# A graph layer with attention over 200,000 edges: fewer TensorE signals in the edge loop, a list buffer in the end of the sums, and the first index copy ahead of the clear

## The chip, the cores and the metric

One core of a Trainium2 chip runs the whole program. The metric is the device time in microseconds (us) of one execution; less is better. TensorE is called PE here, VectorE DVE, ScalarE ACT, GpSimd POOL, and SyncE SP.

## What is computed

12,500 nodes with 256 features, 200,000 edges sorted by their target. A graph attention layer (4 heads of 64), a linear attention block over all nodes (8 heads of 32), and a feed-forward block on the better half of the nodes are added to `x`. The change touches the first two:

```
xn = layernorm(x)
xp = (xn @ W).reshape(n, 4, 64);  a_src, a_dst = sums of xp * att_src, xp * att_dst
alpha = leaky_relu(a_src[src] + a_dst[dst], 0.2)          # self loops added to the edges
w = softmax of alpha over the edges of one target
agg[d] = sum over edges (s, d) of w * xp[s];   gnn = elu(agg + bias)
k, v = layernorm per head of xn @ w_qkv;  kv = k^T v / n;  mix = f(q @ kv + xn) + xn
out = x + gnn + mix, then x + ffn(layernorm(x)) for the better half
```

## The kernel before

**Pass over x.** 49 pairs of tiles of 128 nodes are normalized, turned and projected (`turn`, `project`, `table_rows`). DVE adds a bias to the two projected tiles and SP stores them to the table `tab_d` in DRAM. Beside it the edge lists of each node are cut out, the nodes are sorted by their number of edges into 98 blocks of 128, and POOL scatters each node's list (up to 40 sources) and terms to `rows_d`.

**Start of the edge loop.** SP loads the lists from `rows_d` into a buffer `stg` (in the slot 1 half of the gather buffer `G`) in six groups, `FLAT`. ACT copies each block's list into one flat row of indices `sidxF`, where a block's list overwrites the unused end of the one before it (L1847), and counts the groups on `flat_done`. DVE clears the accumulator `acc` (L1593), then copies the indices of a chunk to `sidx` (`stage`, L1543), and POOL gathers.

**Edge loop.** 51 chunks of 32 edge tiles. A tile is 128 edges, one for each node of a block; two tiles are an item, so a chunk has 16 items. Per chunk:
- POOL: 32 indirect DMAs, one a tile (L1226), into one of two slots of `G`. Before every fourth it waits until PE has read those items two chunks earlier (`oe_used`).
- DVE: waits for the rows (`rows_in`), copies the indices of chunk c+2, computes the softmax terms (`weigh`), ACT takes the exponent, DVE scales the rows in eight groups of four tiles (`scale_group`, L1639) and rescales the running block (`rescale`, L1647). Two groups are scaled first. Then the loop over the items: before each even item one more group is scaled, and each item gets an addition of PE's sum to `acc` (`add_sum`, L1655).
- PE: sums the two tiles of an item by matmuls with the identity into one of two PSUM banks (`sum_item`, L2012). Item i needs the bank of item i-2, so it waits for the addition of that item (`sum_added`).
- SP: stores finished blocks after the sixteenth addition.

The loop carries the second block's work along. In chunks 0 to 21 (mode `kv`) PE makes two key/value products (`kv_product`, L1993), each for a pair of node tiles and in two output tiles. DVE adds the bias (`add_bias`, L1556), ACT squares, DVE reduces (L1562) and normalizes (L1573), and PE adds the pair into the running k^T v (`kv_sums`, L2001). SP loads the input of the second product only after it has finished the previous chunk's stores. Chunks 22 and 23 (`fold0`, `fold1`) prepare weights, chunks 24 to 48 (`mix`) apply them to two pairs each (`mix_up`, `mix_down`, L2030, and the addition L1660), and the last two have the edges alone. Five pairs of the products come ahead of the loop (`first_kv`).

The order of work on each engine is that of the code; engines wait for each other only by the named counters.

Of the kernel before, what the change touches and what calls it, by code (L numbers as in the profile page):

```python
# [12 lines left out]
P = 128  # L13
CT = 32
IT = 2
# [22 lines left out]
def gps_kernel(nc, n_nodes, n_edges, x, src, dst, Wg, att_src, att_dst, g_bias, w_qkv, b_qkv, kln_g, kln_b,  # L38
# [39 lines left out]
    DUMMY = float(NPAD)  # L78
    assert NB == 2 * NP and NP % 2 == 1 and NQ % 2 == 1 and n_edges <= EP and NB % GB == 0 and NB > FLAT[-2]
# [4 lines left out]
    with ctx:  # L84
# [86 lines left out]
        stg = Gf[:, CT * ROW:CT * ROW + NB * W].rearrange("p (b w) -> p b w", w=W)  # L171
# [25 lines left out]
        node_in, flat_done, flat_step = sem("node_in"), sem("flat_done"), sem("flat_step")  # L197
# [835 lines left out]
        def _(sp):  # L1033
# [53 lines left out]
            for q in range(1, NKA + 1):  # L1087
                sp.wait_ge(kv_mm, 2 * q)
                load_xt(q)
            sp.wait_ge(row_out, 16 * NB)  # L1090
# [5 lines left out]
            for q in range(NKA + 1, NK0 + 1):  # L1096
                sp.wait_ge(kv_mm, 2 * q)
                load_xt(q)
# [23 lines left out]
            def keep_sums(c, s, u, mode, following=0):  # L1122

                for j in range({"kv": 2, "kv_last": 1}.get(mode, 0)):
                    settled(sp, kv_mm, 4 * c + 2 * (NK0 + j) + 2)
                    load_xt(2 * c + (NK0 + j + 1))
                if mode == "fold0":
                    sp.wait_ge(kv_acc, NP + 1)
                    landed()
                    load_mix(sp)  # L1130
                    load_turned(0, 0)
                    load_turned(1, 1)
                for m, k in pairs_in(c, mode)[0:following]:
                    settled(sp, m_up, m + 1)
                    load_turned(m + 2, k)
                settled(sp, sum_added, IC * c + IC + NSB)
                landed()
                lo = sp.value_load(itab[0:1, ds(ST0 + 2 * c, 1)], min_val=0, max_val=NB + 1)
                hi = sp.value_load(itab[0:1, ds(ST0 + 2 * c + 1, 1)], min_val=1, max_val=NB + 2)
                with sp.Fori(lo, hi) as b:  # L1140
                    b = nc.s_assert_within(b, 0, NB + 1, skip_runtime_bounds_check_because="block tables hold no other values")
                    store_block(b)
                if mode == "fold1":
                    sp.wait_ge(mw_pe, 3)
                    load_raw(0, 0)
                    load_raw(1, 1)
                for m, k in pairs_in(c, mode):
                    settled(sp, mix_ready, m + 3)
                    sp.dma_start(mix_d[ds(m, 1)].rearrange("a p n -> p (a n)"), xm[:, k].rearrange("p t n -> p (t n)")).then_inc(mix_out[k], 16)
                for m, k in pairs_in(c, mode)[0:following]:  # L1150
                    settled(sp, mix_out[k], 16 * (c - MIX0) + 16)
                    load_raw(m + 2, k)
# [40 lines left out]
        def _(pool):  # L1193
# [24 lines left out]
            def gather(c, s, wait_free):  # L1218
                pool.wait_ge(sidx_ready, c + 1)
                pool.sem_inc(pace, 1)  # L1220
                for t in range(CT):
                    if wait_free and t % 4 == 0:

                        pool.wait_ge(oe_used, IC * (c - 2) + t // IT + 2)
                        pool.sem_inc(pace, 1)
# [6 lines left out]
            pool.wait_ge(flat_done, len(FLAT) - 1)  # L1232
# [32 lines left out]
        def _(dve):  # L1265
# [95 lines left out]
            def table_rows(q):  # L1361
                if q >= 4:
                    dve.wait_ge(tab_out[q % 4], 16 * (q // 4))
                    dve.wait_ge(row_ready, q - 3)
                for t in (0, 1):
                    dve.wait_ge(xp_ready, 2 * q + t + 1)
# [184 lines left out]
            def add_bias(q, s, held):  # L1551

                dve.wait_ge(kv_acc, held)
                for t in (0, 1):
                    dve.wait_ge(kv_mm, 2 * q + t + 1)
# [37 lines left out]
            v.memset(accf, 0.0)  # L1593
            dve.wait_ge(row_out, 16 * NB)
            v.memset(G[:, 0, :, TR:ROW], 0.0)
            dve.wait_ge(flat_done, 1)
            stage(0, 0)
            dve.wait_ge(flat_done, 2)
            stage(1, 1)
            first_kv(NKA, NK0)  # L1600
            dve.wait_ge(flat_done, len(FLAT) - 1)
            lk(v.memset(G[:, 1, :, TR:ROW], 0.0))
# [48 lines left out]
            def add_sum(c, i, b):  # L1651
                dve.wait_ge(sum_added, IC * c + i + NSB)
                dve.wait_ge(oe_used, IC * c + i + 1)
# [8 lines left out]
            def edge_step(c, s, u, mode):  # L1662
# [10 lines left out]
                dve.wait_ge(flat_done, len(FLAT) - 1)  # L1673
                stage(c + 2, s)
# [7 lines left out]
                scale_group(gm, 1)  # L1682
                rescale(c, at[0])
# [95 lines left out]
        def _(act):  # L1779
# [62 lines left out]
            for g, (lo, hi) in enumerate(zip(FLAT, FLAT[1:])):  # L1842
# [5 lines left out]
                act.sem_inc(flat_done, 1)  # L1848

# [7 lines left out]
            act.wait_ge(node_in, 16)  # L1857
            act.sem_inc(pace, 1)
            node_terms(0, 0)
            first_kv(NKA, NK0)  # L1860
# [49 lines left out]
        def _(pe):  # L1910
# [48 lines left out]
            def project(q, s):  # L1959
                pe.wait_ge(xt_ready, q + 1)  # L1960
                for t in (0, 1):
                    for k in (0, 1):
                        last = te.matmul(bank[4 + 2 * s + t][:, 0:ROW], xt[:, q % 4, k, t * P:t * P + P], wcat[:, k, :], start=(k == 0), stop=(k == 1))  # L1963
                    last.then_inc(xp_ready, 1)
# [22 lines left out]
            def kv_product(q):  # L1987
                pe.wait_ge(xtk_in, 16 * q + 16)
                for t in (0, 1):
# [4 lines left out]
                    last.then_inc(kv_mm, 1)  # L1994

            def kv_sums(q, s):
# [8 lines left out]
                last.then_inc(kv_acc, 1)  # L2005

            def sum_item(c, s, i):
# [5 lines left out]
                last.then_inc(oe_used, 1)  # L2013

            def mix_up(m, k, c):
# [5 lines left out]
                last.then_inc(m_up, 1)  # L2021

            def mix_down(m, k):
# [7 lines left out]
                last.then_inc(m_down, 1)  # L2031

            def edge_pe(c, s, u, mode):
# [3 lines left out]
                if mode == "kv" or mode == "fold0":  # L2037
                    kv_sums(q - 2, 0)
                    kv_sums(q - 1, 1)
# [4 lines left out]
                for m, k in pairs_in(c, mode):  # L2044
                    mix_up(m, k, c)
# [8 lines left out]
                for m, k in pairs_in(c, mode):  # L2054
                    mix_down(m, k)
# [44 lines left out]
```

## Time and profile before

| | |
|---|---|
| runs | 3208.62, 3212.45, 3213.40 us; median 3212.45 |
| profiled execution | 3211.02 us, of which the span from the first to the last instruction is 3209.2 |
| mean granted clock of PE | 0.821 |
| busy | PE 69%, DVE 60%, POOL 66%, ACT 26% |
| edge loop | from about 370 to 2,446 us |

A busy share is a mean over stages with different limits. A row of the order of time gives a start, a duration, engine, line, operation, what it writes and reads, how many, and in brackets the engine's idle time before it and what ended that.

### The profile page before, as it was taken

The numbers are of one execution on the slowest core, as the hardware profiler recorded it, in microseconds if no ns is written. First come the engines' busy times: TensorE is split into PE (matmuls) and PEld (weight loads), VectorE is DVE, ScalarE is ACT, GpSimd is POOL, SyncE is SP. The second block draws the span as 40 slices with busy tenths as digits, with TensorE's granted clock in tenths as the row PEclk, the third lists the DMA queues.
The fourth block names the chain that finished last, engine by engine and source line by source line (L and its number), as shares of the span: only waits on it lengthen the run. The fifth ranks groups of instructions, "written<-read, shape, count | busy, mean of one in ns | idle before, by whom it ended". The sixth has DMA issues, their size and how long they took to land.

```text
span 3209.2 us, 38810 instructions
## 1 busy us (share of the span) xinstructions
PE 2199.2 (69%) x8271; PEld 1533.6 (48%) x8271; DVE 1930.6 (60%) x4916; ACT 840.7 (26%) x2245; POOL 2103.3 (66%) x2189
## 2 busy tenths in 40 slices
PE   4547367777777777687677677667652555269998
PEld 3335145555555555454455455445431111158887
DVE  7995457777777777765555555555553777742222
ACT  2224221111111111111111111111110999322221
POOL 4727577777777777777777777777772777144343
PEclk7669678888888888898888888888876677679999
DMA  5537554444444444455555555555542788211111
GB/s 171 151 109 235 90 121 122 125 124 126 125 123 125 125 125 127 130 146 152 152 152 153 153 152 153 153 152 154 151 132 72 216 246 246 90 30 57 52 57 45
DMA packets 259970, 426.68 MB, mean 133 GB/s; under 512 B 73682, under 2 KB 165748, under 8 KB 259764
## 3 DMA queue, kind: packets, MB, share of 16 engines
q0 software_dynamic: 96592, 260.07, 31.1%
q1 hardware_dynamic: 163300, 165.80, 16.4%
q14 instruction: 57, 0.47, 0.0%
q8 instruction: 21, 0.34, 0.0%
HBM read 337.21 MB, written 88.48 MB: 133 GB/s over the span
## 4 chain that ended last, share of the span: by engine, by line
PE 28%; POOL 21%; issue 17%; DVE 15%; ACT 8%; DMA 6%; DVEq 2%; SPq 2%; ACTq 1%; POOLq 0%
POOL G L1226 15%; PE bank L2012 12%; PE bank L910 5%; PE bank L919 5%; PE bank L1993 4%; DVE G L1639 3%; DMA G<-tab_d,sidx 3%; POOL rows_d L1210 3%; POOL G L1203 2%; DMA shared<-xnT_d 2%; DVE acc L1655 2%; DVE bank L1562 2%; ACT L625 2%; ACT G L633 1%; ACT G L635 1%
## 5 line engine op out<-in xcount | busy, mean ns | idle before, releaser
L1226 POOL DMA_INDIRECT G<-tab_d,sidx x1632 | 1545.3, 947 | 526.0 <-issue 470.9
L2012 PE MATMUL bank<-G,ident 128*128 128x264 f32 x3264 | 923.9, 438 | 458.2 <-DVE G L1639 412.3
L2012 PEld LDWEIGHTS bank<-G,ident 128*128 128x128 f32 x3264 | 662.2, 214 | 729.2 <-issue 422.4
L1639 DVE TENSOR_TENSOR G<-G,bank 128x1024 f32<-128x1024 f32 x408 | 491.6, 1215 | 1.8
L1655 DVE TENSOR_TENSOR acc<-acc,bank 128x264 f32 x816 | 348.2, 427 | 184.3 <-PE bank L2012 156.9
L1993 PE MATMUL bank<-kvw,shared 128*128 128x512 f32 x392 | 238.6, 765 | 103.2 <-DMA shared<-xnT_d 78.7
L1881 ACT ACTIVATE bank<-work 128x196 f32<-128x196 f32 x51 | 17.2, 338 | 939.4 <-DVE work L1626 939.4
L1963 PE MATMUL bank<-G,acc 128*128 128x264 f32 x392 | 134.1, 500 | 97.4 <-DVE acc L1367 75.1
L1993 PEld LDWEIGHTS bank<-kvw,shared 128*128 128x128 f32 x392 | 94.9, 251 | 214.2 <-issue 204.6
L608 PE MATMUL bank<-G,ident 128*128 128x512 f32 x98 | 83.0, 942 | 156.4 <-POOL G L590 156.4
L883 POOL DMA_INDIRECT out<-G,acc x49 | 48.8, 996 | 192.0 <-DVEq L998 182.5
L910 PE MATMUL bank<-G 128*128 128x256 f32 (+1 forms) x800 | 174.6, 377 | 0.0
L919 PE MATMUL bank<-G 128*128 128x256 f32 x784 | 173.1, 379 | 0.0
L1556 DVE TENSOR_TENSOR shared<-bank,bkv 128x512 f32<-128x512 f32 x98 | 65.4, 689 | 178.5 <-PE bank L1993 136.8
L919 PEld LDWEIGHTS bank<-G 128*128 128x128 f32 x784 | 148.9, 190 | 20.2
L910 PEld LDWEIGHTS bank<-G 128*128 128x128 f32 x800 | 148.7, 191 | 19.0
L992 DVE TENSOR_TENSOR G<-bank,G 128x512 f32<-128x512 f32 (+1 forms) x25 | 17.0, 681 | 233.6 <-PE bank L919 233.6
L1963 PEld LDWEIGHTS bank<-G,acc 128*128 128x128 f32 x392 | 91.4, 245 | 127.3 <-DVE acc L1367 102.6
L958 ACT ACTIVATE G<-bank,G 128x256 f32<-128x256 f32 (+1 forms) x200 | 83.0, 466 | 252.6 <-PE bank L910 252.6
L1210 POOL DMA_INDIRECT rows_d<-G,pos_i x98 | 95.2, 972 | 82.1 <-DVE pos_i L1450 52.5
L1203 POOL DMA_INDIRECT G<-pair_d,acc x98 | 99.9, 1019 | 65.6 <-issue 29.3
L1826 ACT ACTIVATE bank<-shared 128x512 f32<-128x512 f32 x98 | 57.0, 597 | 307.3 <-DVEq L1563 159.7
(398 smaller groups left out, 3188.4 us busy)
## 6 DMA issues: line engine op xcount, KB each, us to landing
G<-tab_d,sidx POOLq DMA_INDIRECT x1632
acc<-x_in SPq DMA_DIRECT2D x98, 256.0 KB, 4.2
shared<-xnT_d SPq DMA_DIRECT2D x98, 256.0 KB, 3.9
accP_d<-acc SPq DMA_DIRECT2D x100, 132.0 KB
tab_d<-acc SPq DMA_DIRECT2D x49, 260.0 KB, 3.3
xnT_d<-acc SPq DMA_DIRECT2D x49, 256.0 KB, 2.1
mix_d<-acc SPq DMA_DIRECT2D x49, 256.0 KB, 2.6
G<-mix_d SPq DMA_DIRECT2D x49, 256.0 KB, 3.8
```

What stands on the lines that cost most here:

```text
L608: te.matmul(sbank[s][:, :], ident[:, :], t1[:, s].rearrange("p t n -> p (t n)"), start=True, stop=False)
L910: last = te.matmul(bank[j][:, (f % 2) * D:(f % 2) * D + n], w1f[:, k, f * P:f * P + P], zt[:, s, k, 0:n], start=(k == 0), stop=(k == 1))
L919: last = te.matmul(bank[5 + s][:, t * D:t * D + D], hf[:, s, f, t * P:t * P + P], w2f[:, f, :], start=(f == 0), stop=(f == FC - 1))
L958: last = a.activation(hf[:, s, f, 0:n], bank[j][:, (f % 2) * D:(f % 2) * D + n], ACT.Gelu_apprx_tanh, bias=b1f[:, f:f + 1])
L1203: g.indirect_dma_start(out=win[:, k % 3, b].rearrange("p w k -> p (w k)"), out_offset=None, in_=pair_d, in_offset=bass.IndirectOffsetOnAxi ...
L1210: g.indirect_dma_start(out=rows_d, out_offset=bass.IndirectOffsetOnAxis(ap=pos_i[:, b:b + 1], axis=0), in_=rowN[:, b, :], in_offset=None). ...
L1226: g.indirect_dma_start(out=G[:, s, t, 0:TR], out_offset=None, in_=tab_d, in_offset=bass.IndirectOffsetOnAxis(ap=sidx[:, s, t:t + 1], axis= ...
L1639: v.tensor_tensor(gm[:, q4], gm[:, q4], W1[:, q4][:, :, :, None].to_broadcast([P, 4, HG, CG]), ALU.mult).then_inc(g_ready, 1)
L1655: v.tensor_tensor(a, a, bank[1 + i % NSB][:, 0:ROW], ALU.add).then_inc(sum_added, 1)
L1963: last = te.matmul(bank[4 + 2 * s + t][:, 0:ROW], xt[:, q % 4, k, t * P:t * P + P], wcat[:, k, :], start=(k == 0), stop=(k == 1))
L1993: last = te.matmul(pbank[t][:, :], xtk[:, k, t * P:t * P + P], kvw[:, k, :], start=(k == 0), stop=(k == 1))
L2012: last = te.matmul(bank[1 + i % NSB][:, 0:ROW], ident[:, :], G[:, s, i * IT + k, :], start=(k == 0), stop=(k == IT - 1))
```

## The change

- PE tells after every second item of the edge sums, once for the two tiles of a key/value product, once for two column-sum steps, once for two blocks of the mix part, and once for both projected tiles in the pass over x. The waits on the other side follow, and DVE waits at the even item for both.
- The list buffer `stg` lies in the last 15 blocks of the accumulator instead of in slot 1 of `G`. So the second gather no longer waits for all lists. SP waits for two early stores out of that region (`dummy_out`, `pair_out`) ahead of the list loads.
- DVE's first index copy comes ahead of the clear, which leaves out the 15 blocks; ACT zeroes these after the last list (`late_zero`).
- ACT does the squares and roots of `first_kv` between the list groups instead of behind them all.
- In every chunk the copy of the indices for chunk c+2 comes after two scalings instead of ahead of `weigh`.

The core of the diff (a line of dots leaves lines out; `mix_up` is changed as `mix_down` is, and further waits follow the new counts):

```diff
@@
-        stg = Gf[:, CT * ROW:CT * ROW + NB * W].rearrange("p (b w) -> p b w", w=W)
+        LATE = NB + 2 - -(-NB * W // ROW)
+        stg = accf[:, LATE * ROW:LATE * ROW + NB * W].rearrange("p (b w) -> p b w", w=W)
@@ SP
             for q in range(1, NKA + 1):
-                sp.wait_ge(kv_mm, 2 * q)
+                sp.wait_ge(kv_mm, q)
                 load_xt(q)
+            sp.wait_ge(dummy_out, 16)
+            sp.wait_ge(pair_out, 32)
             sp.wait_ge(row_out, 16 * NB)
...
-                    settled(sp, kv_mm, 4 * c + 2 * (NK0 + j) + 2)
+                    settled(sp, kv_mm, 2 * c + (NK0 + j + 1))
@@ POOL
-                        pool.wait_ge(oe_used, IC * (c - 2) + t // IT + 2)
+                        pool.wait_ge(oe_used, IC // 2 * (c - 2) + t // 4 + 1)
...
             gather(0, 0, False)
-            pool.wait_ge(flat_done, len(FLAT) - 1)
             gather(1, 1, False)
@@ DVE
+                dve.wait_ge(xp_ready, q + 1)
                 for t in (0, 1):
-                    dve.wait_ge(xp_ready, 2 * q + t + 1)
...
                 dve.wait_ge(kv_acc, held)
+                dve.wait_ge(kv_mm, q + 1)
                 for t in (0, 1):
-                    dve.wait_ge(kv_mm, 2 * q + t + 1)
...
-            v.memset(accf, 0.0)
             dve.wait_ge(row_out, 16 * NB)
             v.memset(G[:, 0, :, TR:ROW], 0.0)
+            v.memset(G[:, 1, :, TR:ROW], 0.0)
             dve.wait_ge(flat_done, 1)
             stage(0, 0)
+            v.memset(accf[:, 0:LATE * ROW], 0.0)
             dve.wait_ge(flat_done, 2)
             stage(1, 1)
             first_kv(NKA, NK0)
-            dve.wait_ge(flat_done, len(FLAT) - 1)
-            lk(v.memset(G[:, 1, :, TR:ROW], 0.0))
...
                 dve.wait_ge(sum_added, IC * c + i + NSB)
-                dve.wait_ge(oe_used, IC * c + i + 1)
+                if i % 2 == 0:
+                    dve.wait_ge(oe_used, IC // 2 * c + i // 2 + 1)
...
-                dve.wait_ge(flat_done, len(FLAT) - 1)
-                stage(c + 2, s)
                 weigh(c, s, ck)
...
                 scale_group(gm, 0)
                 scale_group(gm, 1)
+                dve.wait_ge(flat_done, len(FLAT) - 1)
+                stage(c + 2, s)
+                dve.wait_ge(late_zero, 1)
                 rescale(c, at[0])
@@ ACT
+            spread_lists(0)
+            spread_lists(1)
...
-            act.wait_ge(node_in, 16)
-            act.sem_inc(pace, 1)
-            node_terms(0, 0)
-            first_kv(NKA, NK0)
+            for g in range(2, len(FLAT) - 1):
+                if g < NK0:
+                    square(g, slot(g))
+                    root(g, rs[:, slot(g)])
+                spread_lists(g)
+                if g == 3:
+                    act.wait_ge(node_in, 16)
+                    act.sem_inc(pace, 1)
+                    node_terms(0, 0)
+            late = accf[:, LATE * ROW:].rearrange("p (k n) -> p k n", n=ROW // 3)
+            a.copy(late, zb[:, None, 0:ROW // 3].to_broadcast([P, (NB + 2 - LATE) * 3, ROW // 3])).then_inc(late_zero, 1)
@@ PE
-                    last.then_inc(xp_ready, 1)
+                last.then_inc(xp_ready, 1)
...
-                    last.then_inc(kv_mm, 1)
+                last.then_inc(kv_mm, 1)
-
-            def kv_sums(q, s):
+            def kv_sums(q, s, signal=1):
...
-                last.then_inc(kv_acc, 1)
+                if signal:
+                    last.then_inc(kv_acc, signal)
...
-                last.then_inc(oe_used, 1)
+                if i % 2:
+                    last.then_inc(oe_used, 1)
...
-                last.then_inc(m_down, 1)
+                if signal:
+                    last.then_inc(m_down, signal)
+
+            def told(mode, k):
+
+                return 1 if mode == "mix_last" else 2 * k
...
-                    kv_sums(q - 2, 0)
-                    kv_sums(q - 1, 1)
+                    kv_sums(q - 2, 0, 0)
+                    kv_sums(q - 1, 1, 2)
...
-                    mix_down(m, k)
+                    mix_down(m, k, told(mode, k))
```

How rows move. DVE in a product chunk, from the last scaling ahead of the items to the second addition, before (`bank1` and `bank2` hold the sums of even and odd items):

```order
L1639 TENSOR_TENSOR G<-G,bank6 128x4x256 [waits vfac]
L1653 REGISTER_ALU [waits sum_added]
L1655 TENSOR_TENSOR acc<-acc,bank1 128x264 [waits oe_used]
L1652 REGISTER_ALU
L1655 ISA [waits oe_used,sum_added]
L1655 TENSOR_TENSOR acc<-acc,bank2 128x264
```

and of the change:

```order
L1641 TENSOR_TENSOR G<-G,bank6 128x4x256 [waits vfac]
L1658 TENSOR_TENSOR acc<-acc,bank1 128x264 [waits oe_used,sum_added]
L1654 REGISTER_ALU
L1658 ISA [waits sum_added]
L1658 TENSOR_TENSOR acc<-acc,bank2 128x264
```

The wait for PE (`oe_used`) has gone from the odd addition, and the even one's now stands for both items.

DVE at the start of the loop, before:

```order
L1593 MEMSET acc 128x26400 [waits tab_out2,xt_out2,xt_out1,tab_out3,tab_out1,xt_out3,xt_out0,tab_out0]
L1595 MEMSET G 128x32x4 [waits row_out]
L1543 CAST sidx<-sidxF 128x32 [waits flat_done] x2
L1556 TENSOR_TENSOR shared<-bank7,bkv 128x2x256 [waits kv_mm,kv_acc]
L1556 TENSOR_TENSOR shared<-bank3,bkv 128x2x256 [waits kv_mm]
```

and of the change:

```order
L1597 MEMSET G 128x32x4 [waits xt_out2,tab_out2,tab_out3,xt_out1,xt_out3,tab_out1,row_out,xt_out0,tab_out0]
L1598 MEMSET G 128x32x4
L1546 CAST sidx<-sidxF 128x32 [waits flat_done]
L1601 MEMSET acc 128x22440
L1546 CAST sidx<-sidxF 128x32 [waits flat_done]
L1559 TENSOR_TENSOR shared<-bank7,bkv 128x2x256 [waits kv_mm,kv_acc]
```

The long clear has moved between the two index copies.

ACT between list groups 2 and 3 in the change (before, the copies of one group, now L1854, follow those of another with nothing but the loads L1850 between):

```order
L1830 ACTIVATE bank0<-shared 128x512 [waits flat_step,kv_var,kv_biased]
L1830 ACTIVATE bank4<-shared 128x512 [waits kv_var,kv_biased]
L1834 ACTIVATE bank6<-bank6 128x32 [waits kv_var]
L1850 TENSOR_LOAD itab
L1850 ISA x32
```

The squares and the root of a product now stand ahead of the group's loads.

## Rows read from the trace of the kernel before

**Rows 1.** The page: the costliest group (count | busy us, mean ns | idle before).
```profile
L1226 POOL DMA_INDIRECT G<-tab_d,sidx x1632 | 1545.3, 947 | 526.0 <-issue 470.9
```

**Rows 2.** One line's instructions, L1226: duration ns min/median/max, first and last start.
```profile
L1226 POOL DMA_INDIRECT G<-tab_d,sidx x1632: 942/946/1175, 370.5 to 2415.0; - x182
```

**Rows 3.** The waits: us in total, times, longest.
```profile
DVE sidx L1543 <- DMA G<-tab_d,sidx: 185.4, 26, 16.3
...
POOL G L1226 <- PE bank L2012: 28.9, 85, 1.5
```

**Rows 4.** DVE in order of time: the rescaling of chunks 0 and 21.
```profile
447.19 0.41 DVE L1647 TENSOR_TENSOR acc<-acc,bank 128x256 f32 x1
...
1290.95 0.42 DVE L1647 TENSOR_TENSOR acc<-acc,bank 128x256 f32 x1
```

**Rows 5.** DVE in order of time: product chunk 15, and the next one's first bias.
```profile
1040.78 0.69 DVE L1556 TENSOR_TENSOR shared<-bank,bkv 128x512 f32<-128x512 f32 x1 [4.25 <-PE bank L1993]
1043.47 0.69 DVE L1556 TENSOR_TENSOR shared<-bank,bkv 128x512 f32<-128x512 f32 x1 [1.99 <-PE bank L1993]
...
1050.13 0.42 DVE L1655 TENSOR_TENSOR acc<-acc,bank 128x264 f32 x1
1051.66 0.43 DVE L1655 TENSOR_TENSOR acc<-acc,bank 128x264 f32 x1 [1.11 <-PE bank L2012]
...
1055.66 0.99 DVE L1655 TENSOR_TENSOR acc<-acc,bank 128x264 f32 x2
1056.57 1.21 DVE L1639 TENSOR_TENSOR G<-G,bank 128x1024 f32<-128x1024 f32 x1
...
1058.40 0.43 DVE L1655 TENSOR_TENSOR acc<-acc,bank 128x264 f32 x1 [0.27 <-PE bank L2012]
...
1061.92 0.42 DVE L1655 TENSOR_TENSOR acc<-acc,bank 128x264 f32 x1
1062.62 0.43 DVE L1655 TENSOR_TENSOR acc<-acc,bank 128x264 f32 x1 [0.28 <-PE bank L2012]
...
1072.74 1.29 DVE L1556 TENSOR_TENSOR shared<-bank,bkv 128x512 f32<-128x512 f32 x2 [1.86 <-PE bank L2003]
```

**Rows 6.** PE in order of time: a first product, then chunk 15.
```profile
985.55 3.60 PE L1993 MATMUL bank<-kvw,shared 128*128 128x512 f32 x8
...
1036.97 6.46 PE L1993 MATMUL bank<-kvw,shared 128*128 128x512 f32 x8 [3.67 <-DMA shared<-xnT_d]
1047.56 8.27 PE L2012 MATMUL bank<-G,ident 128*128 128x264 f32 x24 [4.13 <-DVE G L1639]
1056.14 8.31 PE L2012 MATMUL bank<-G,ident 128*128 128x264 f32 x32 [0.31 <-DVE acc L1655]
1065.44 2.05 PE L2012 MATMUL bank<-G,ident 128*128 128x264 f32 x8 [1.00 <-DVE acc L1655]
```

**Rows 7.** PE by windows, pass over x: us, busy (x), granted clock, DMA share, GB/s.
```profile
265.00:275.00 10.00, 7.70 (x38) 1.00 0.86 255
```

**Rows 8.** DVE and ACT in order of time at the start of the loop.
```profile
347.41 22.06 DVE L1593 MEMSET acc<- 128x26400 f32 x1 [5.45 <-issue]
...
369.53 0.20 DVE L1543 CAST sidx<-sidxF 128x32 int32<-128x32 int16 x2
...
350.98 5.23 ACT L1847 CAST sidxF<-G 128x40 f32 x16 [11.26 <-issue]
361.35 5.22 ACT L1847 CAST sidxF<-G 128x40 f32 x16 [5.13 <-issue]
...
414.51 0.18 ACT L1830 ACTIVATE bank<-bank 128x32 f32<-128x32 f32 x1 [1.51 <-DVE bank L1564]
```

**Rows 9.** Groups by line and form: ACT's copy of 512 columns.
```profile
L1799 ACT COPY acc<-bank 128x512 f32<-128x512 f32 x49 | 28.3, 577 | 49.2 <-PE bank L1956 49.2
```

**Rows 10.** DVE in order of time: the last chunk's second and last addition.
```profile
2428.81 0.43 DVE L1655 TENSOR_TENSOR acc<-acc,bank 128x264 f32 x1 [1.01 <-PE bank L2012]
...
2443.32 0.43 DVE L1655 TENSOR_TENSOR acc<-acc,bank 128x264 f32 x1 [0.46 <-PE bank L2012]
```

**Rows 11.** DVE in order of time: a mix chunk's second block.
```profile
1449.02 0.69 DVE L1660 TENSOR_TENSOR acc<-acc,bank 128x512 f32<-128x512 f32 x1 [2.68 <-PE bank L2030]
```

## Prediction before the run

> **What bounds the kernel now.** I read the costliest groups first, then the waits, then one chunk on each engine in order of time. POOL is busy for 66% of the span, which names no limit over the whole, so the question is who waits in the edge loop. There POOL issues one indirect DMA of table rows per tile, 1,632 of them, 947 ns each and 0.29 us of "issue" between two [rows 1]. The first starts at 370.5 us and the last at 2415.0 [rows 2], so one costs 1.253 us and a chunk of 32 costs 40.1. POOL's waits for PE sum to 28.9 us over 85 rows [rows 3]; most of each is the usual gap of 0.3, so some 4 us are idle. POOL is nearly full.
>
> That is half of it. DVE waits for a chunk's rows only 26 times in 51 chunks [rows 3], and all 26 lie behind the first part. In chunks 0 to 21, where the loop also does the key and value products ("product chunks"), DVE arrives late at every gather. The rescaling instructions of chunks 0 and 21 stand at 447.19 and 1290.95 us, 21 chunks in 843.76 us or 40.18 each [rows 4]. So a chain through SP, PE and DVE runs freely at POOL's own pace. POOL may not overwrite a slot before PE has read the chunk two earlier from it, so a chain slower than 40.1 us holds POOL back, and what POOL loses is not made up.
>
> The chain in one such chunk [rows 5, 6]: the second product starts at 1036.97, when its transfer has landed. DVE adds the bias at 1040.78 and 1043.47, as each tile ends, reduces squares and scales two groups of rows. PE starts the sums at 1047.56, and DVE alternates one scaling (1.2 us) with two additions, the first at 1050.13. The sixteenth addition releases SP, SP sends the next transfer, and the next chunk begins.
>
> **The change part by part.**
>
> *Sums told in pairs.* Before, an even addition waits for its own item only, and PE works on the odd item meanwhile. Afterwards PE tells after the odd item, so the even addition waits for both, and the loop is closed: even addition, PE's two items, signal, next even addition. The addition at 1055.66 lets PE start at 1056.14, 0.48 us. From there to the addition of the pair's second item at 1058.40 are 2.26 us [rows 5, 6], which fits the 2.05 of a pair that runs alone (1065.44) plus a signal. So a pair costs 0.48 + 2.26 = 2.74 us. Before, from 1055.66 to 1061.92, three pairs take 6.26, or 2.09 each. In this chunk the first even addition moves from 1050.13 to 1051.66, when item two is done. PE starts the next pair at 1052.14; part of it still falls on the low clock, so the next even addition comes near 1054.7. Four periods on is 1065.7, and its odd one, 0.57 later, 1066.3 instead of 1062.62 [rows 5]: +3.7 us. The last two pairs have squares and norms between them, over 2 us each, and hide theirs. Where the clock rises earlier it is about +3.5. I take 3.65.
>
> *One signal for both product tiles.* The bias of tile 0 starts at 1043.47 instead of 1040.78, and the two then follow each other: +0.60, a bias in a row of two taking that long more. The two column-sum steps signal once too. The 1.86 us that DVE waited at 1072.74 was for the first of two equal steps, so this wait grows by about as much. The 4.25 us that DVE then waits for the product cover it [rows 5]; uncovered it would be 1.8 a chunk.
>
> *Index copy behind two scalings.* It leaves a stretch that those 4.25 us cover and enters one on the chain: two such copies take 0.20 [rows 8], I take 0.1 for one. It may not come too late for POOL: it stands ahead of PE's second item, which POOL needs anyway.
>
> Together 3.65 + 0.60 + 0.10 = 4.35 us a chunk, rounded to 4.4, since PE idles a little longer before a product that is slow already (3.67 us idle, then 6.46 us) [rows 6]. Bounds: 3.3 if the clock rises early everywhere, 5.3 if the idle time costs a slow pair now and then. Times 21: 92.4 us, bounds 69 and 111.
>
> Would the clock fall in the new rhythm? The first pairs of a chunk run at half clock, the 1.2 GHz level, and there a pair would take up to twice its 2.05 us. Late in the pass over x PE has 7.70 us of work in 10, in bursts of 2 to 3 us, and holds a granted clock of 1.00, the 2.4 GHz level [rows 7]; the new rhythm is 2.05 in 2.74, nearly the same. I leave it high.
>
> Could fewer signals free PE instead? The product at 985.55 has a signal in its middle and passes its eight records in 3.60 us, 0.45 each, without a break [rows 6]. The sum has nothing for it. The Trainium skill ("TensorE: Matmul & The Clock Gate", "The cost: per-tile semaphore tail") says that each increment lengthens a tail by 26.3 ns; by it, an estimate, some eleven increments fewer would give back 0.3 us a chunk and the time would be 3298. This trace does not show it.
>
> *Start of the loop.* The clear of the accumulator runs from 347.41 to 369.47, ahead of the first index copy at 369.53 [rows 8]. ACT ends the first list group at 356.2 (350.98 + 5.23). So the first copy can go at 356.3 and the first gather near 357.3, 13 us earlier, and the second needs no lists. But the chain starts later than that. ACT now does squares and roots between the list groups: group 2 waits for the shorter clear (22.06 x 22440/26400 = 18.8, to 375.3) and what follows it. Squares and root take 2.8 (two squares of 0.6, a wait of 1.51, a root of 0.18), a list group 5.1 of loads and 5.2 of copies [rows 8], the node terms 3. Summed up, group 5 (18 entries instead of 16) ends near 430, and the zeroing of 3,960 columns near 434: 4.5 us if it is priced per column by the copy of 512 columns in 577 ns [rows 9], 3 if part of that is fixed. The exponent of chunk 0 follows near 437, and reduction and scaling put its rescaling near 442, against 447.19 [rows 4]. 5.4 us are won, bounds 0 and 9. The rest of the 13 us POOL loses again: it meets the chain in chunk 2.
>
> *Last chunk.* It lies behind the last gather. Its second addition is at 2428.81 and its last at 2443.32 [rows 10]. With 2428.81 as the first even one, the next at +2.9 and then 2.74 a pair, the last even one is at 2448.2 and the last at 2448.8: +5.5.
>
> *Mix chunks.* The waits for rows are 185.4/26 = 7.1 us a chunk there [rows 3], so the chain needs 33. The pairs add 5.4 as in the last chunk. The first block's addition now waits for the second's product, which was done at 1449.02 after a wait of 2.68 [rows 11], and two in a row cost up to 0.6 more. PE is done earlier by about as much. That makes 38.5, under 40.1: hidden, with 1.6 us to spare.
>
> *Pass over x.* Its second half follows POOL's scatter of rows, so one signal for two tiles costs nothing at its end.
>
> Sum, against the profiled 3211.0 (span 3209.2; the median of the runs is 1.4 higher): 3211.0 - 5.4 + 92.4 + 5.5 = 3303.5, so **3304 us**.
>
> **Rivals.** (a) *Faster*: the chain has slack that I misread and stays at or under 40.1 us a chunk. POOL then starts early and stays full: 3198, or 3206 if only the 5.4 stay. For it: POOL hardly waits now. Against it: DVE is late at every gather of 22 chunks. It decides below +0.25 us a chunk (5.4/21). Chance 0.08. (b) *No change*: the chain pays about what the start gives, 3205 to 3217: 0.03. (c) *Mix chunks bind too*: the low clock stays a pair longer, the chain there comes to 41 or 42 us, and 26 chunks add 1 to 2 each, less POOL's lead: 3320 to 3355. For it: only 1.6 us of room. Chance 0.15. (d) *POOL blocked by the clear*: the 18.8 us clear now runs beside the first gather. If POOL could issue nothing in it, gather 2 would come near 456, some 10 us after the chain lets it. From chunk 3 on the chain is the later one, so in my case this adds nothing; under (a) it would leave 3216. The trace has no gather beside a long clear. The Trainium skill ("SBUF — State Buffer", "Who interferes with whom") has DVE lock POOL out in its two-port modes and names copies, casts and scalar operations for them, no clear; by it (d) falls away. (e) My own case, 0.74, chance of (d) within it.
>
> **How the numbers follow.** My case spans 3211 + 69 - 9 + 4 = 3275 to 3211 + 111 + 7 = 3329. The range goes below it, for pairs covered more often than I see, and above it into (c): 3262 to 3340. A measurement of this kernel tells about 0.2%, 6.4 us, from no change. Faster 0.08, within it 0.03, slower 0.89.
>
> **What would show it.** Rescaling to rescaling in product chunks 44 to 45 us instead of 40.18. Even additions with a wait for PE of 0.6 to 0.8 us and odd ones with none. POOL's wait for PE larger by 80 to 90 us, all before chunk 24. First gather near 357, first rescaling near 442. DVE still waiting 1 to 3 us for rows in mix chunks. The prediction is wrong if a pair still takes 2.1 us, or if DVE waits for gathers in the product chunks.

## The result, and the profile after

| | before | after |
|---|---|---|
| median of the runs, us | 3210.64 (3206.9 to 3215.07, 8 runs) | 3306.17 (3299.97 to 3314.86, 8 runs) |
| profiled execution (its span), us | 3211.02 (3209.2) | 3318.73 (3316.9) |

The ratio is 1.0296, 95% interval 1.0283 to 1.0310: 95.5 us slower. 3304 us were forecast. The profiled execution lies 12.6 us above its own median, so sizes are taken from medians, and the trace tells where the time went.

The page's costliest group, POOL's gathers, then the same line by itself and the waits. They answer to [rows 1 to 3].

```profile
L1230 POOL DMA_INDIRECT G<-tab_d,sidx x1632 | 1545.9, 947 | 625.8 <-issue 475.3
```
```profile
L1230 POOL DMA_INDIRECT G<-tab_d,sidx x1632: 940/946/1159, 356.5 to 2514.4; - x182
```
```profile
DVE acc L1658 <- PE bank L2030: 360.4, 363, 2.5
...
PE bank L2030 <- DVE acc L1658: 253.8, 357, 1.1
...
POOL G L1230 <- PE bank L2030: 136.8, 68, 11.4
...
DVE work L1612 <- DMA G<-tab_d,sidx: 28.6, 7, 8.9
```

A gather still takes 947 ns. POOL does the same work and stands idle 100 us more, nearly all of it waiting for PE (136.8 us, 28.9 before). Its first gather comes 14 us earlier, its last 99.4 us later. DVE, which before waited 26 times for rows, does so 7 times: it is late almost everywhere.

DVE in order of time, the rescalings of chunks 0, 21 and 50. They answer to [rows 4].

```profile
443.96 0.41 DVE L1649 TENSOR_TENSOR acc<-acc,bank 128x256 f32 x1
...
1390.37 0.41 DVE L1649 TENSOR_TENSOR acc<-acc,bank 128x256 f32 x1
...
2525.63 0.41 DVE L1649 TENSOR_TENSOR acc<-acc,bank 128x256 f32 x1
```

From chunk 0 to 21 there are 946.4 us, 45.07 a chunk where it was 40.18. From chunk 21 to 50 there are 1135.3 us; before it was 1290.95 to 2425.71, or 1134.8. The last rescaling of the kernel before:

```profile
2425.71 0.41 DVE L1647 TENSOR_TENSOR acc<-acc,bank 128x256 f32 x1
```

So the loss up to the last rescaling lies in the 22 product chunks, and none in the mix chunks. Of POOL's 136.8 us, 132 come before 1430 us, that is in the product chunks.

DVE, then PE in one such chunk. They answer to [rows 5, 6].

```profile
1034.32 1.00 DVE L1658 TENSOR_TENSOR acc<-acc,bank 128x264 f32 x2 [0.85 <-PE bank L2030]
...
1037.07 1.00 DVE L1658 TENSOR_TENSOR acc<-acc,bank 128x264 f32 x2 [0.61 <-PE bank L2030]
...
1039.82 1.00 DVE L1658 TENSOR_TENSOR acc<-acc,bank 128x264 f32 x2 [0.61 <-PE bank L2030]
...
1060.73 1.29 DVE L1559 TENSOR_TENSOR shared<-bank,bkv 128x512 f32<-128x512 f32 x2 [3.64 <-PE bank L2020]
...
1069.57 1.29 DVE L1559 TENSOR_TENSOR shared<-bank,bkv 128x512 f32<-128x512 f32 x2 [3.94 <-PE bank L2010]
```
```profile
1034.81 2.05 PE L2030 MATMUL bank<-G,ident 128*128 128x264 f32 x8 [0.60 <-DVE acc L1658]
1037.56 2.05 PE L2030 MATMUL bank<-G,ident 128*128 128x264 f32 x8 [0.70 <-DVE acc L1658]
...
1063.01 6.52 PE L2010 MATMUL bank<-kvw,shared 128*128 128x512 f32 x8 [2.40 <-DMA shared<-xnT_d]
```

Before, 24 to 32 of PE's records stood in one row without a gap. Now each pair is a row of 8, with 0.70 us of idle time for DVE ahead of it, and DVE waits 0.61 us for PE ahead of each pair of additions. Each engine waits for the other in turn, 2.75 us a round. That is the closed loop; 2.74 were worked out.

The start, on DVE, then on POOL, then on ACT. These answer to [rows 8].

```profile
355.41 0.18 DVE L1546 CAST sidx<-sidxF 128x32 int32<-128x32 int16 x1 [10.07 <-ACTq L1855]
360.21 18.76 DVE L1601 MEMSET acc<- 128x22440 f32 x1 [4.62 <-issue]
```
```profile
359.04 0.95 POOL L1230 DMA_INDIRECT G<-tab_d,sidx  x1 [0.30 <-issue]
360.29 0.94 POOL L1230 DMA_INDIRECT G<-tab_d,sidx  x1 [0.30 <-issue]
361.54 0.94 POOL L1230 DMA_INDIRECT G<-tab_d,sidx  x1 [0.30 <-issue]
...
447.65 0.94 POOL L1230 DMA_INDIRECT G<-tab_d,sidx  x1 [11.42 <-PE bank L2030]
```
```profile
433.03 3.49 ACT L1877 CAST acc<-zb 128x3960 f32<-128x3960 bf16 x1
...
438.85 0.34 ACT L1898 ACTIVATE bank<-work 128x196 f32<-128x196 f32 x1
```

Gathers issued inside the 18.76 us clear take 0.94 us, like the one ahead of it. Where POOL comes to chunk 2, it gives back 11.42 of its 14 us in one wait for PE.

The last chunk, against [rows 10]:

```profile
2533.20 1.00 DVE L1658 TENSOR_TENSOR acc<-acc,bank 128x264 f32 x2 [2.45 <-PE bank L2030]
...
2550.60 0.43 DVE L1658 TENSOR_TENSOR acc<-acc,bank 128x264 f32 x1 [0.49 <-DVE acc L1658]
```

From rescaling to last addition are 25.0 us, where it was 17.6 (2425.71 to 2443.32).

A mix chunk's two blocks, which answer to [rows 11]. The two additions now follow one wait of 5.56 us. Before, each had its own, 2.76 and 2.68 us, so DVE waits hardly longer: 135.8 us in all chunks together, for 133.5.

```profile
1534.18 1.29 DVE L1663 TENSOR_TENSOR acc<-acc,bank 128x512 f32<-128x512 f32 x2 [5.56 <-PE bank L2050]
```

### The profile page after: what moved, and what is told of

It reads as the page before. It is cut to its first block, busy times and chain, and to the rows that moved or that the text cites. A ratio compares the mean times of both kernels' runs of the same rounds, so it can differ in the third digit from the quotient of the medians.

```text
span 3316.9 us, 38334 instructions
## 1 busy us (share of the span) xinstructions
PE 2242.8 (68%) x8271; PEld 1535.7 (46%) x8271; DVE 1947.7 (59%) x4916; ACT 847.2 (26%) x2246; POOL 2103.6 (63%) x2189
## 4 chain that ended last, share of the span: by engine, by line
PE 40%; DVE 17%; issue 14%; POOL 13%; ACT 8%; DMA 3%; DVEq 3%; SPq 1%; ACTq 1%; POOLq 0%
PE bank L2030 22%; POOL G L1230 7%; PE bank L912 5%; PE bank L921 5%; DVE acc L1658 5%; PE bank L2010 4%; POOL rows_d L1214 3%; POOL G L1207 2%; DMA shared<-xnT_d 2%; PE bank L2050 2%; DVE bank L1565 2%; DVE G L1641 2%; ACT L627 1%; ACT G L635 1%; ACT G L637 1%
## 5 line engine op out<-in xcount | busy, mean ns | idle before, releaser
L2030 PE MATMUL bank<-G,ident 128*128 128x264 f32 x3264 | 963.9, 445 | 536.9 <-DVE G L1641 283.0
```

Of the source, the lines that this page charges most:

```text
L2030: last = te.matmul(bank[1 + i % NSB][:, 0:ROW], ident[:, :], G[:, s, i * IT + k, :], start=(k == 0), stop=(k == IT - 1))
```

## The experiments

Twelve kernels. Each ratio is to runs of the kernel before on the same chip: their median is 3211.39 us for the first four rows, 3213.70 for the next four and 3217.45 for the last four.

| kernel | median, us | ratio (95%) | us a product chunk |
|---|---|---|---|
| pairs alone | 3312.19 | 1.0323 (1.0303 to 1.0343) | 44.61 |
| new start alone | 3209.91 | 0.9994 (0.9985 to 1.0003) | 40.03 |
| product's single signal alone | 3225.89 | 1.0047 (1.0034 to 1.0061) | 40.77 |
| all but the pairs | 3222.49 | 1.0033 (1.0021 to 1.0046) | 40.81 |
| after, load ahead of stores | 3233.85 | 1.0065 (1.0049 to 1.0080) | 41.01 |
| the other signals alone | 3212.34 | 0.9996 (0.9986 to 1.0005) | 40.11 |
| start alone, exponents first | 3197.88 | 0.9954 (0.9941 to 0.9968) | 40.30 |
| pairs for items 0 to 7 | 3285.62 | 1.0221 (1.0205 to 1.0237) | 43.92 |
| before, load ahead of stores | 3214.19 | 0.9989 (0.9980 to 0.9998) | 38.85 |
| exponents first, load ahead of stores | 3199.84 | 0.9944 (0.9930 to 0.9958) | 38.79 |
| after, extra matmuls | 3278.68 | 1.0187 (1.0171 to 1.0202) | 43.29 |
| after, load ahead, extra matmuls | 3220.03 | 1.0008 (0.9999 to 1.0017) | 39.20 |

The last column is from each trace, rescaling of chunk 0 to that of chunk 21, over 21. A value well under POOL's 40.1 means that DVE, which starts behind the gathers, catches up with them; it is not saved time as such.

### Which part of the change costs

**Pairs alone.** The kernel before with this, and POOL's wait set to match:

```diff
-                dve.wait_ge(oe_used, IC * c + i + 1)
+                if i % 2 == 0:
+                    dve.wait_ge(oe_used, IC // 2 * c + i // 2 + 1)
...
-                last.then_inc(oe_used, 1)
+                if i % 2:
+                    last.then_inc(oe_used, 1)
```

> The kernel before with one part of the change alone: the matmuls of the edge loop signal once for two items, DVE waits once for two additions, POOL waits for pairs. Theory (a closed loop of an addition pair and the next pair's matmuls on the chain that runs freely in the 22 product chunks): a pair takes 2.74 us where it took 2.09, so the rescales of the product chunks stand 4.0 to 4.4 us further apart than before (44.2 to 44.6 us, the product's own signal not being in it), 21 x 4.2 = 88, plus 5.5 to 7.4 us at the last chunk: 3302 to 3308 us, say 3303, with the first gather at its old place. POOL waits for PE some 110 to 140 us. Rival A (the loss comes from the product's single signal or from the reordered start, pairs being hidden behind POOL's gathers): 3209 to 3213. Rival B (half the loss each): about 3255.

Measured +100.8 us, above the range expected. That is also more than the whole change, though the intervals of the two ratios overlap. Its rescalings 0 and 21:

```profile
445.98 0.41 DVE L1647 TENSOR_TENSOR acc<-acc,bank 128x256 f32 x1
...
1382.73 0.42 DVE L1647 TENSOR_TENSOR acc<-acc,bank 128x256 f32 x1
```

+4.43 us a chunk. The pairs are the cause; the reordered start and the other signals are not needed for the loss.

**All but the pairs**: the changed kernel, with the reverse edit (the waits of DVE and POOL too).

```diff
-                if i % 2:
-                    last.then_inc(oe_used, 1)
+                last.then_inc(oe_used, 1)
```

> The changed kernel with one signal for each item of the sums again, and DVE and POOL waiting for items. Theory: the pairs were the loss; what is left is the start (-3.2 us) and the product's signal (0.6 to 0.7 us for each of 21 chunks, +13 to 15): 3220 us, 3207 where the product's signal is hidden. The last chunk is back at 17.6 us from its rescale to its last addition. Rival (the pairs are not the cause): 3290 or above.

+0.33%, as expected: 11 us are left of 95.5.

**The product's signal alone**, in the kernel before, its waits set to match:

```diff
-                    last.then_inc(kv_mm, 1)
+                last.then_inc(kv_mm, 1)
```

> The kernel before with one signal for each key and value product in place of two, nothing else. Theory: the bias of the first tile waits for both, 0.6 us longer for each of two products, of which the chain feels half: 21 x 0.6 = 13 us, 3223 us, since in the kernel before the chain of the additions and the gathers of POOL are nearly level (40.2 us a chunk) and any lengthening shows. Rival (DVE has other work to go to, or PE finishes sooner without the second signal): 3211, the same.

Measured +14.5 us, +0.59 us a chunk.

**The new start alone**: the changed kernel with every signal as before, beside the two edits above also these, and alike for the mix products and the projected tiles.

```diff
-                    kv_sums(q - 2, 0, 0)
-                    kv_sums(q - 1, 1, 2)
+                    kv_sums(q - 2, 0)
+                    kv_sums(q - 1, 1)
```

> The changed kernel with all the PE signals as they were before, so only the start is the new one: the lists spread at the end of the head, the first index copy ahead of the shortened clear, the last columns cleared by ACT. Theory: the trace of the changed kernel has the first rescale 3.2 us earlier, and the loop behind it then runs as before: 3210.6 - 3.2 = 3207.4 us (3205 to 3209). Rival (the early clear and ACT's zero copy slow something in the loop, or the lead that POOL no longer has over PE in chunk 2 costs): 3211 or above. Rival (the loop takes the gain back since POOL is the bound only from its first gather): the gain is that of the first gather, 370.5 to 356.5, at most 14 us: 3197.

−1.5 us, which cannot be told from none; 3.2 were expected. The 14 us of the first gather came to nothing, as in the changed kernel: POOL again waits 11.32 us for PE at 448.36.

**The other signals alone**: the kernel before with the same lines the other way round (column sums, mix products, projected tiles).

> The kernel before with only the signals merged that were costed at nothing: one for both key and value sums of a chunk, one for both up and both down products of a mix chunk, one for both projected tiles in the pass over x. Theory: all of them lie behind POOL's gathers or ACT's work: 3211 us, 3209 to 3214. Rival (the mix chunks become the bound, as the chain of 39 us has only 1 us below POOL's 40): some of the 22 mix chunks longer by 1 us, up to 3235.

No difference, nor in the mix chunks. The Trainium skill ("TensorE: Matmul & The Clock Gate", "The cost: per-tile semaphore tail") gives 26.3 ns for each increment, in the tail of packed tiles; no run here shows a gain from leaving out increments, nor would so small a one stand out.

### How many pairs: a dose

The kernel before with pairs for items 0 to 7 alone; the waits of DVE and POOL follow.

```diff
-                last.then_inc(oe_used, 1)
+                if i % 2 or i > 7:
+                    last.then_inc(oe_used, 1)
```

> The kernel before with one signal for two items for items 0 to 7 of each chunk alone, items 8 to 15 keep one each. Theory (each pair behind another closes the loop and adds 0.65 us, as far as DVE has nothing else that lies beside it; DVE's reduces and the norms stand between the additions 11 to 15, where a longer pair is partly hidden): the first half has somewhat over half of the loss, 2.2 to 2.6 us a product chunk of the 4.4 us that all eight cost, 21 x 2.4 = 50, and 3 us at the last chunk: 3264 us (3256 to 3272). Rival (a loss for the use of pairs as such, such as POOL's coarser wait): as with all eight, 3300 to 3312. Rival (slack in POOL's favour takes up a loss below some us): 3211 to 3220.

Missed: +72 us, not 53. The first four pairs make 3.74 us a chunk, the last four only 0.7. The first additions and matmuls of one chunk show why (DVE, then PE):

```profile
1016.59 1.00 DVE L1656 TENSOR_TENSOR acc<-acc,bank 128x264 f32 x2 [1.26 <-PE bank L2013]
...
1021.11 1.00 DVE L1656 TENSOR_TENSOR acc<-acc,bank 128x264 f32 x2 [2.38 <-PE bank L2013]
...
1023.79 1.00 DVE L1656 TENSOR_TENSOR acc<-acc,bank 128x264 f32 x2 [0.55 <-PE bank L2013]
```
```profile
1012.66 3.88 PE L2013 MATMUL bank<-G,ident 128*128 128x264 f32 x8 [4.12 <-DVE G L1639]
1017.07 3.89 PE L2013 MATMUL bank<-G,ident 128*128 128x264 f32 x8 [0.52 <-DVE acc L1656]
1021.59 2.05 PE L2013 MATMUL bank<-G,ident 128*128 128x264 f32 x8 [0.63 <-DVE acc L1656]
```

The first two pairs take 3.88 us, not 2.05. The granted clock is 0.50 there (the 1.2 GHz level) and 1.00 (2.4 GHz) in the third:

```profile
1012.70:1016.50 3.80, 3.80 (x8) 0.50 0.13 35
1017.10:1020.90 3.80, 3.80 (x8) 0.50 0.27 70
1021.60:1023.60 2.00, 2.00 (x8) 1.00 0.40 117
```

Columns: stretch, us, busy time of PE, granted clock, DMA share, GB/s. Ahead of those pairs PE stood idle 4.12 us for DVE's scaling. Additions that waited 2.2 us or more for PE between the rescalings of chunks 0 and 21: none in the kernel before, 8 after, 23 with pairs alone, 20 with half the pairs.

**Extra matmuls.** The changed kernel, and behind the second product:

```diff
+                if mode == "kv":
+                    pe.wait_ge(sum_added, IC * c + 1)
+                    for _ in range(5):
+                        te.matmul(bank[1][:, 0:512], ident[:, :], kvw[:, 0, :], start=True, stop=True)
```

> The changed kernel, where PE makes five more matmuls of 128x512 into the first sum bank after the second product of each of the 22 product chunks, in the 4.8 us in which it waits for the scaled rows (their result is never read). Theory on the size of the loss (in 1 to 3 of the first pairs of a chunk PE runs at the low clock, 3.9 us a pair for 2.05, because it stood idle before them, and with pairs the whole of that lies on the chain): the clock stays high, the first pairs take 2.05 us, and a chunk is 2 us shorter: 3306 - 21 x 2 = 3264 us (3250 to 3280). Rival (the clock does not follow from that idle time, or the extra matmuls at the low clock take 4.5 us and end later than the rows are scaled): no gain, or up to 1 us a chunk lost: 3306 to 3327.

PE in one chunk:

```profile
1041.38 5.22 PE L2010 MATMUL bank<-kvw,shared 128*128 128x512 f32 x8 [3.40 <-DMA shared<-xnT_d]
1046.44 4.45 PE L2070 MATMUL bank<-kvw,ident 128*128 128x512 f32 x10
1051.33 2.05 PE L2030 MATMUL bank<-G,ident 128*128 128x264 f32 x8 [0.43 <-DVE G L1641]
1054.54 2.05 PE L2030 MATMUL bank<-G,ident 128*128 128x264 f32 x8 [1.17 <-DVE acc L1658]
```

Work that nobody reads makes the kernel 1.1% faster (1.0187 for 1.0296), some 35 us of the 42 expected. In the change the first pair of a chunk took 3.4 to 3.9 us in all of chunks 0 to 20; here it takes 2.05, except in the first chunk, and of the long waits one is left.

### Who pays: the chain or POOL

SP sent the load for a chunk's second product behind the stores of the previous sums. Now the load goes first:

```diff
-                for j in range({"kv": 2, "kv_last": 1}.get(mode, 0)):
-                    settled(sp, kv_mm, 2 * c + (NK0 + j + 1))
-                    load_xt(2 * c + (NK0 + j + 1))
+                for j in range({"kv": 2}.get(mode, 0)):
+                    settled(sp, kv_mm, 2 * c + (NK0 + j + 2))
+                    load_xt(2 * c + (NK0 + j + 2))
```

and the load of the first one ahead of the loop.

> The changed kernel, with SP's load for the second product of a chunk issued before the stores of the finished sums in place of behind them; the signals stay as changed. Theory (with the pairs the chain of DVE and PE sets the pace of the 22 product chunks, and POOL waits): PE's wait of 2.4 us for that load, and DVE's 3.9 us for the product behind it, lie on the chain, so a chunk gets 2 to 3 us shorter, 45.1 to 42.1 to 43.1, and the time falls by 21 x 2.5 = 52 to about 3254 (3243 to 3265). Rival (the pairs cost elsewhere, POOL or the exponents set the pace, or the product is not on the path of a chunk): no change, 3303 to 3309.

```profile
1047.47 3.70 PE L2012 MATMUL bank<-kvw,shared 128*128 128x512 f32 x8 [0.88 <-DVE shared L1561]
```

Larger than expected: −74 us by the ratios, 4.1 a chunk. In the change the second product waited 2.1 to 4.7 us for the DMA and then took 5.35 to 6.77 us. Now it waits 0.88 us for DVE in nearly every chunk, and takes 3.70 us in 7 of 21 chunks (as above) and some 5.4 in the other 14. So most of the gain is the wait, and a smaller part a shorter product. The fast product isn't all gain either: the pairs behind the one above run at a granted clock of 0.50, three of them.

```profile
1006.77 5.40 PE L2012 MATMUL bank<-kvw,shared 128*128 128x512 f32 x8 [0.88 <-DVE shared L1561]
1056.18 3.89 PE L2032 MATMUL bank<-G,ident 128*128 128x264 f32 x8 [5.00 <-DVE G L1643]
1060.66 3.89 PE L2032 MATMUL bank<-G,ident 128*128 128x264 f32 x8 [0.60 <-DVE acc L1660]
1065.25 3.77 PE L2032 MATMUL bank<-G,ident 128*128 128x264 f32 x8 [0.70 <-DVE acc L1660]
```

The same edit on the kernel before:

> The kernel before with SP's load for the second product of a chunk issued before the stores of the sums, the same edit that took 72 us off the changed kernel. Theory (in the kernel before POOL's gathers set the pace of the product chunks, 40.0 us a chunk, and the chain only just reaches them): the chain gets 3 to 4 us shorter, which nobody waits for, except that the waits of POOL for PE in these chunks (16.8 us between 450 and 1350 us of the trace) fall to what the mix chunks show, 1.2 us in 100: 3211 - 5 = 3206 us (3202 to 3211). Rival (the chain sets the pace before too): 3211 - 21 x 3.4 = 3140, or to where POOL binds.

```profile
446.55 0.41 DVE L1649 TENSOR_TENSOR acc<-acc,bank 128x256 f32 x1
...
1262.32 0.41 DVE L1649 TENSOR_TENSOR acc<-acc,bank 128x256 f32 x1
```

−3.3 us, of some 5 expected, where the same edit gives 74 after. The rescalings of the first four chunks now stand 34 to 36 us apart, until DVE has caught up with POOL; from chunk 6 on they stand 40 apart. So the freed chain would do a chunk in 34, and POOL's 40 us set the time. Here every second product of the 21 chunks takes 3.68 to 3.70 us:

```profile
1047.61 3.70 PE L1995 MATMUL bank<-kvw,shared 128*128 128x512 f32 x8 [0.18 <-DMA shared<-xnT_d]
```

With the load out of the way the change's chain takes 41 us a chunk and this one 34. So there the pairs and the product's signal cost the chain 7 us, more than the 4.9 that the two kernels without this edit show.

Both cures on the changed kernel:

> The changed kernel, pairs and all, with SP's load ahead of the stores and PE's five extra matmuls both. Theory (the pairs lengthen only the chain, and the time shows it only as far as the chain is longer than POOL's 40.0 us a chunk): the chain, 41.0 us a chunk with the load moved alone, gets 1 to 2 us shorter and falls below POOL's pace, POOL's waits nearly go, and the time is about 3212 us (3206 to 3220) with the pairs still in. Rival (the pairs have a price of their own, such as in POOL's coarser release of buffers): 3230 or above.

```profile
445.34 0.41 DVE L1651 TENSOR_TENSOR acc<-acc,bank 128x256 f32 x1
...
1268.44 0.41 DVE L1651 TENSOR_TENSOR acc<-acc,bank 128x256 f32 x1
```
```profile
DVE work L1614 <- DMA G<-tab_d,sidx: 48.6, 16, 8.4
...
POOL G L1232 <- PE bank L2032: 24.2, 44, 11.1
```

The pairs are all in, and the time is that of the kernel before: the ratio's interval holds 1. The chain takes 39.20 us a chunk, under POOL's 40, and POOL's waits for PE are back at 24.2 us, 11.1 of them the one at chunk 2. In the product chunks a pair costs only where its chain is the longest. At the end of the loop no gathers cover it: the last chunk still takes 25.0 us from its rescaling to its last addition, for 17.6. That fits the kernel before with the same load edit, whose ratio of 0.9989 (0.9980 to 0.9998) is lower than this 1.0008 (0.9999 to 1.0017), by some 6 us.

### A version that beats both

With the new start alone, DVE was done with its part of chunk 0's weights at 421 us, added two biases and waited 16.17 us for ACT, which did the last lists and its clear first. Here ACT does chunk 0's exponents first, and DVE waits for the clear at the chunk's end:

```diff
+                else:
+                    square(NK0, 0)
+                    exponents(0)
                 spread_lists(g)
```

> The start of the changed kernel with all the old signals, and ACT does the exponents of chunk 0 ahead of the last group of the lists and of the clear of the last columns (which it did behind both, and for which DVE waited 16 us at 424 us); DVE waits for ACT's clear at the end of chunk 0 in place of ahead of its rescale. Theory (POOL is the bound from its first gather on, and lost the 14 us it had won there in a wait of 11.3 us at chunk 2 for PE's first sums): the copy of the indices for chunk 2 comes at about 438 us, POOL starts that chunk at 438.5 in place of 448, and everything behind it moves with it: 3210 - 9.5 = 3200 us (3197 to 3204). Rival (the loop behind is bound by the chain and not by POOL, or ACT's later work takes it back): 3208 to 3211.

DVE, the copy of the indices and the rescaling of chunk 0:

```profile
433.97 0.38 DVE L1546 CAST sidx<-sidxF 128x32 int32 x1 [4.45 <-ACTq L1854]
434.20 0.42 DVE L1649 TENSOR_TENSOR acc<-acc,bank 128x256 f32 x1
```

−15.8 us against the kernel before, and some 13 by the ratios against the new start alone, where 9.5 were expected. The first rescaling is 13 us earlier than before, and POOL's wait of 11 us at chunk 2 is gone (its longest for PE is now 1.9). With the load ahead of the stores as well:

> The kernel with the new start, the exponents of chunk 0 ahead of the last lists and the old signals, with SP's load ahead of the stores as well. Theory: the start's 13 to 16 us stay, and POOL's waits for PE between 450 and 1350 us (22.8 us, where the mix chunks show 1 in 100) fall by 5 to 14: 3198 - 8 = 3190 us (3184 to 3196), a ratio of 0.993 to before. Rival (POOL's small waits are not from the chain): 3198.

−17.6 us, ratio 0.9944. The interval overlaps that of 0.9954, so whether the load adds anything here isn't settled.

## Why the prediction was right, point by point

- **The bound.** Right, and shown: the chain runs freely in the product chunks, POOL hardly has room beside it. The load moved ahead gives 74 us where the chain is the longer and 3 where POOL is. POOL's waits for PE grew by 108 us in the trace, where 80 to 90 were forecast.
- **The pairs, 3.65 us a product chunk.** Right mechanism, 2.75 us a round for the 2.74 worked out; the size was too small: 4.43 alone. The working gave the low clock one part of the second pair. With pairs the second often runs at it altogether, and DVE waits 2.45 us for it. Half the dose with 84% of the chunk's loss, and the extra matmuls, show where the rest lies. The bound of 5.3 had named it as "now and then".
- **The product's signal, 0.60.** Right alone: 0.59. What it adds beside the pairs is open. By medians pairs alone stand 6 us above the whole change, with overlapping intervals; by the traces, 44.61 us a chunk, they stand 0.46 below it, but the change's profiled execution was a long one. The medians of the parts sum to 3211 + 100.8 + 14.5 − 1.5 = 3325, 19 us above what the change took. One difference is in the rows: with pairs alone the second pair runs at the low clock in every product chunk, and the second product takes 5.4 us in most of them. In the change the second pair is slow in 8 of 21, but the product takes up to 6.8. So the low clock seems to fall on other work; why it does is not shown.
- **The start, −5.4.** Mis-sized: −3.2 in the trace, −1.5 in the run of its own. The clear began 4.6 us after the index copy, a gap of DVE's issue that the working set at nothing, and ended at 379.0 instead of 375.3, with the lists behind it. The row of the clear before had such a gap in its brackets, 5.45 us [rows 8]. That POOL loses the rest at chunk 2 was right (11.4 us).
- **The last chunk, +5.5.** It took 7.4: one pair has a wait of 2.45 us in place of 0.61, again the low clock. With pairs alone, where no addition of the last chunk waits so long, it took some 5.3.
- **Mix chunks hidden.** Right: 1135.3 us for 1134.8. Rival (c) is out. From chunk 25 to 29 the rescalings stand 37.1 to 38.1 us apart, near the 38.5 worked out for the chain. One sign failed: DVE was to wait 1 to 3 us for rows in each mix chunk, and it does not wait for them before 2037 us. The chain leaves the product chunks behind the gathers and wins only some 2.5 us a chunk back.
- **POOL blocked by the clear.** Out: gathers at 0.94 us inside it. The Trainium skill ("SBUF — State Buffer", "Who interferes with whom") says that a DVE instruction with at most one input in SBUF, outside the two-port modes, does not contend with GpSimd. These gathers agree.
- **The sum.** That 3304 comes so near 3306 is partly luck. Taking the start (−3.2) and the last chunk (+7.4) from the trace, the 95.5 us of the medians leave some 91 for the product chunks, where 92.4 were forecast. But alone the pairs cost more than forecast, and the parts sum to more than the whole. The start came out 2.2 us worse and the last chunk 1.9.

## What to carry to other kernels

Before signals are merged, look whether the waiting engine uses the first half while the producer makes the second: with two buffers in turn, one signal for two closes the loop, and each round costs the latency both ways. That costs time only where this chain is the longest; two chains within a per cent of each other need both to be priced, and the cheapest cure may lie elsewhere on the chain, here in the order of two DMAs on SP's queue. A wait ahead of PE's work is to be priced with what it does to the clock behind it.

## What the runs showed of the hardware

- Idle time costs PE twice. In the kernel before, the second product waited 2.1 to 4.2 us for a DMA and took 5.1 to 6.7 us where it is recorded in one row, at a granted clock of 0.57 in the one of 6.46 us. With the load ahead it waited at most 0.73 and took 3.68 to 3.70 us in all 21 chunks, at 1.00 in the one shown.
- PE stands idle some 4.8 us for the scaled rows ahead of a chunk's sums. In the change, ten records of needless matmuls in that wait brought the first pair of sums from 3.4 to 3.9 us down to 2.05 in all but the first chunk, and the time down by 1.1%.
- A clear of 18.76 us on DVE leaves POOL's indirect DMAs at 0.94 us each.
- ACT cleared 3,960 columns in 3.49 us, 0.9 ns a column, where the copy of 512 columns from PSUM takes 577 ns [rows 9], 1.1 ns a column.
